# Both ends of an attention block over an image are re-ordered, and in even plain steps the output tiles are spread out

### Which function is being tuned?

```python
def reference(x, wq, wk, wv, dwq, dwk, dwv, scale, ln1_w, ln1_b, ln2_w, ln2_b):   # x: (4, 192, 64, 64) f32
    def _ref(x):
        x_norm = _layernorm_c(x, ln1_w, ln1_b)                 # over the 192 channels of each pixel
        q = _dwconv3x3(_conv1x1(x_norm, wq), dwq)
        k = _dwconv3x3(_conv1x1(x_norm, wk), dwk)
        v = _dwconv3x3(_conv1x1(x_norm, wv), dwv)
        q, k, v = (a.reshape(B, 8, 24, 4096) for a in (q, k, v))
        q = q / jnp.maximum(jnp.linalg.norm(q, axis=-1, keepdims=True), EPS_NORM)
        k = k / jnp.maximum(jnp.linalg.norm(k, axis=-1, keepdims=True), EPS_NORM)
        attn = jax.nn.softmax(jnp.einsum('bndl,bnel->bnde', q, k) * scale[None], axis=-1)   # 24 x 24 a head
        out = jnp.einsum('bnde,bnel->bndl', attn, v).reshape(B, C, H, W)
        return _layernorm_c(out, ln2_w, ln2_b)
    return x + _ref(_gn(x))                                     # _gn: group norm, 32 groups of 6 channels
```

### What does the change do?

The diff is shown whole. `EVEN` orders PE and ACT in even steps that hold no softmax; only steps 6 and 10 have output tiles in it. At the start the load for the statistics of chunk 6 moves behind the first copies of planes. Stages 1 to 3 of a group norm move in front of the statistics and the first taps of their step on DVE. At the end one output tile moves into step 15, one in front of the attention transposes; the sums of squares of the last four chunks go from POOL to DVE; the last pair's six half tiles are grouped so that the first of its chunks is whole after two tiles of three, each with its own evacuation; and `dk` gets a buffer of its own.

```diff
@@ -60,7 +60,7 @@
     return d + 7 if 4 <= d + 7 < CH else None
 
 
-EVEN = "o0 o1 o2 d0 var d1 T0 d2 T1 c0 ovar T2 c1 c2 mean gram c3"
+EVEN = "d0 var d1 T0 d2 o0 T1 o1 c0 T2 o2 c1 c2 ovar mean gram c3"
 ODD = "gm d0 var d1 gv T0 d2 ovar T1 c0 T2 c1 c2 mean gram c3 c4"
 SOFT = "n d0 rk var d1 at T0 d2 o0 T1 o1 c0 T2 o2 c1 mean c2 ovar gram c3"
 ORDERS = {
@@ -69,9 +69,9 @@
     -1: "c0 mean c1 c2 var@2 c3 c4",
     0: "d0 d1 T0 d2 T1 c0 T2 c1 c2 mean gram c3",
     CH - 2: "d0 d1 T0 d2 T1 T2",
-    CH - 1: "d0 gram@14 d1 T0 d2 T1 T2 gram",
-    CH: "n o0@10 rk o1@10 at o2@10",
-    CH + 1: "o0@12 ovar@10 o1@12 ovar@11 o2@12 o0@14 ovar@12 o1@14 ovar@13 o2@14 ovar@14 ovar@15",
+    CH - 1: "d0 gram@14 d1 T0 d2 o0@10 T1 T2 gram",
+    CH: "n o1@10 rk o2@10 at",
+    CH + 1: "o0@12 ovar@10 o1@12 ovar@11 o2@12 o0@14 ovar@12 o1@14 ovar@13 ovar@14 o2@14 ovar@15",
 }
 
 
@@ -186,7 +186,7 @@
         ow = sb("ow", [128, 2, G3, HN])
         osq = sb("osq", [128, 2, N])
         rstd2 = sb("rstd2", [128, HN])
-        dk = osq[0:32, 1, 0:384].rearrange("p (u c) -> p u c", u=12)
+        dk = sb("dk", [32, 12, 32])
 
         slot = [ctx.enter_context(nc.psum_tensor(f"slot{i}", [128, N], F32)) for i in range(3)]
         stat = ctx.enter_context(nc.psum_tensor("stat", [128, HN], F32))
@@ -220,7 +220,7 @@
         attn_done = sem("attn_done"); sm_step = sem("sm_step")
         xr_in = [sem("xr_in0"), sem("xr_in1")]
         xr_late = [sem(f"xr_late{i}") for i in range(4)];
-        o_mm = sem("o_mm"); o_done = sem("o_done"); ow_last = sem("ow_last"); x3_in = [sem(f"x3_in{g}") for g in range(3)]; osum_half = sem("osum_half"); osum_done = sem("osum_done"); ovar_done = sem("ovar_done")
+        o_mm = sem("o_mm"); o_done = sem("o_done"); o_copied = sem("o_copied"); sq_half = sem("sq_half"); x3_in = [sem(f"x3_in{g}") for g in range(3)]; osum_half = sem("osum_half"); osum_done = sem("osum_done"); ovar_done = sem("ovar_done")
         ln2_step = sem("ln2_step"); r2_done = sem("r2_done"); fin_done = sem("fin_done")
         fin_half = sem("fin_half")
         stored = [sem("stored0"), sem("stored1")]
@@ -238,6 +238,13 @@
         def square_of(q, g):
 
             return late_sq[:, (q - LATE_OUT) // 2, g] if q >= LATE_OUT else osq[:, min(g, 1)]
+
+        def last_banks(g):
+
+            return (((0, 0), (0, 1)), ((0, 2), (1, 2)), ((1, 0), (1, 1)))[g]
+
+        def last_square(i, g):
+            return late_sq[:, 1, 0:G3].rearrange("p a (i n) -> p i a n", i=2)[:, i, g]
 
         def out_rstd(q):
             return {11: rstd[:, :], 12: gsum, 14: rstd[:, :], 15: gsum}.get(q, rstd2[:, :])
@@ -288,6 +295,10 @@
             if at < 0:
                 return setup_act, 2
             what, n, c = RING[at]
+            if what == "o" and c == CH - 6 and n == 2:
+                return o_copied, 1
+            if what == "o" and c == LATE_OUT and n == 2:
+                return o_copied, 2
             return {"o": (o_done, out_n(c, n)), "d": (devac_done, c * NQ + n + 1),
                     "T": (tevac_done, c * NQ + n + 1), "c": (evac_done, conv_n(c, n))}[what]
 
@@ -380,13 +391,15 @@
                             sp.wait_ge(dw_done, NQ * (e - 1) + t + 1)
                         sp.wait_ge(evac_done, conv_n(e, t))
                         replicate(e, t, EARLY if e % 4 < 3 else EARLY + LATE)
+                    if t == NQ - 1 and d == -1:
+                        load_stats(6)
                     if t == 0 and d >= 0 and stats_of(d + 1):
                         load_stats(stats_of(d + 1))
                 if in_range(e) and e % 4 < 3:
                     for t in range(NQ):
                         sp.wait_ge(evac_done, conv_n(e + 1, t))
                         replicate(e, t, LATE)
-                if d < 0:
+                if d in (-3, -1):
                     load_stats(stats_of(d + 1))
                 if 4 <= d + 4 < CH:
                     load_z(d + 4)
@@ -484,10 +497,6 @@
                     sum_g(d + 3)
                 if out and soft_at(d):
                     sum_out(d - 4)
-            sum_out(LATE_OUT)
-            pool.wait_ge(o_done, out_n(CH - 2, 1))
-            late = square_of(CH - 2, 0)
-            nc.gpsimd.tensor_tensor(late, late, square_of(CH - 2, 1), ALU.add).then_inc(osum_half, 1)
 
         @block.scalar
         def _(act):
@@ -643,10 +652,15 @@
                 act.wait_ge(o_mm, out_n(q, g))
                 if 0 < q < LATE_OUT:
                     act.wait_ge(fin_done, q)
-                if q == CH - 2 and g == 2:
+                if q == CH - 2:
+                    last_evacuate(g, ps)
+                    return
+                if g == 2 and q >= CH - 6:
+                    if q < LATE_OUT:
+                        act.wait_ge(osum_half, q // 2 + 1)
                     nc.scalar.activation(square_of(q, g), ps[:, :], ACT.Square).then_inc(o_done, 1)
                     nc.scalar.activation(out_pair(q)[:, :, g], ps[:, :].rearrange("p (i n) -> p i n", i=2), ACT.Copy,
-                                         scale=vec[:, g, 2:3]).then_inc(ow_last, 1)
+                                         scale=vec[:, g, 2:3]).then_inc(o_copied, 1)
                     return
                 nc.scalar.activation(out_pair(q)[:, :, g], ps[:, :].rearrange("p (i n) -> p i n", i=2), ACT.Copy,
                                      scale=vec[:, g, 2:3])
@@ -655,6 +669,17 @@
                 if q < LATE_OUT and g == 2:
                     act.wait_ge(osum_half, q // 2 + 1)
                 nc.scalar.activation(square_of(q, g), ps[:, :], ACT.Square).then_inc(o_done, 1)
+
+            def last_evacuate(g, ps):
+
+                banks = last_banks(g)
+                for n, (i, gg) in enumerate(banks):
+                    last = nc.scalar.activation(last_square(i, gg), ps[:, HN * n:HN * n + HN], ACT.Square)
+                last.then_inc(o_done, 1)
+                for n, (i, gg) in enumerate(banks):
+                    last = nc.scalar.activation(out_pair(CH - 2)[:, i, gg], ps[:, HN * n:HN * n + HN], ACT.Copy,
+                                                scale=vec[:, gg, 2:3])
+                last.then_inc(o_copied, 1)
 
             def depth_evacuate(tok):
                 _, t, c = tok
@@ -864,10 +889,17 @@
                 if 0 <= at < len(split_taps(d)):
                     split_tap(*split_taps(d)[at])
 
+            def copied(q):
+
+                if q < CH - 6:
+                    dve.wait_ge(o_done, out_n(q - q % 2, 2))
+                else:
+                    dve.wait_ge(o_copied, {10: 1, 11: 1, 12: 2, 13: 2, 14: 4, 15: 5}[q])
+
             def scale_output(q):
                 ob, factor = out_pair(q - q % 2)[:, q % 2], out_rstd(q)
                 dve.wait_ge(r2_done, q + 1)
-                dve.wait_ge(o_done, out_n(q - q % 2, 2))
+                copied(q)
                 nc.vector.tensor_tensor(ob, ob, spread(factor), ALU.mult).then_inc(fin_half, 1)
 
             def add_residual(q):
@@ -906,6 +939,14 @@
                     dve.wait_ge(osum_half, q // 2 + 1)
                 nc.vector.tensor_tensor(first, first, square_of(q, g), ALU.add).then_inc(osum_half if g == 1 else osum_done, 1)
 
+            def add_last_squares(i):
+
+                dve.wait_ge(o_done, out_n(CH - 2, 1 + i))
+                first = last_square(i, 0)
+                nc.vector.tensor_tensor(first, first, last_square(i, 1), ALU.add).then_inc(sq_half, 1)
+                dve.wait_ge(sq_half, i + 1)
+                nc.vector.tensor_tensor(first, first, last_square(i, 2), ALU.add).then_inc(osum_done, 1)
+
             def softmax(b, stage):
                 if stage == 0:
                     dve.wait_ge(norm_done, (b + 1) * NQ * 4)
@@ -915,11 +956,9 @@
                     nc.vector.tensor_scalar(ns32[:, :], nrm, 1e-24, None, ALU.max).then_inc(ns_done, 1)
                 elif stage == 2:
                     dve.wait_ge(rn_done, b + 1)
-                    if b > 0:
-                        dve.wait_ge(osum_done, min(2 * b, 5))
                     col = rn[:, :].rearrange("p (u o) -> p u o", o=1).to_broadcast([32, 12, 32])
                     eye = ident[0:32, 0:32].rearrange("p (o c) -> p o c", o=1).to_broadcast([32, 12, 32])
-                    nc.vector.tensor_tensor(dk, col, eye, ALU.mult).then_inc(dk_done, 1)
+                    nc.vector.tensor_tensor(dk[:, :, :], col, eye, ALU.mult).then_inc(dk_done, 1)
                 elif stage == 3:
                     dve.wait_ge(rk_mm, b + 1)
                     nc.vector.tensor_tensor(qs[:, :], q_col, scl[:, :], ALU.mult).then_inc(sm_step, 1)
@@ -1005,23 +1044,21 @@
                 else:
                     if ln:
                         sum_squares(d + 2)
+                    if gn:
+                        for stage in range(1, 4):
+                            group_norm((d + 3) // 4, stage)
                     if stats_of(d):
                         statistics(stats_of(d))
                     tap_pair(d, 0)
                 if gn_at(d + 1):
```

(51 more changed lines are left out.)

### What did one profiled run look like?

The page is one execution under the profiler, slowest core; times in us unless marked ns, Lnnn a source line. Parts: engine busy times, 40 slices in busy tenths (PEclk is TensorE's granted clock), DMA queues, the critical chain, the costliest instruction groups (busy, mean ns, idle before and its releaser), DMA issues.

```text
span 666.7 us, 10990 instructions
## 1 busy us (share of the span) xinstructions
PE 617.3 (93%) x4084; PEld 328.5 (49%) x4084; DVE 478.6 (72%) x527; ACT 433.1 (65%) x940; POOL 97.8 (15%) x97
## 2 busy tenths in 40 slices
PE   2897899999999989999999999999999999998962
PEld 1632556555555345455556345455556355675210
DVE  2674488687957669649996669549886569398586
ACT  1446385958584956859594866859494876766661
POOL 3000020302030502122020312022020310000040
PEclk9679899999999999999999999999999999999995
DMA  9427886769648686379858565378538455674175
GB/s 200 68 47 156 172 191 159 148 148 190 151 94 174 133 205 163 85 194 209 212 120 203 103 163 165 87 195 214 141 85 212 94 131 159 168 209 110 28 187 145
DMA packets 86428, 100.33 MB, mean 150 GB/s; under 512 B 13604, under 2 KB 63336, under 8 KB 86376
## 3 DMA queue, kind: packets, MB, share of 16 engines
q1 hardware_dynamic: 85680, 99.19, 63.6%
q10 hardware_dynamic: 696, 0.45, 0.3%
HBM read 35.11 MB, written 12.58 MB: 72 GB/s over the span
## 4 chain that ended last, share of the span: by engine, by line
PE 76%; DVE 10%; ACT 5%; issue 3%; DMA 2%; SPq 2%; POOL 0%; ACTq 0%; DVEq 0%; POOLq 0%
PE slot L1129 23%; PE slot L1144 20%; PE stat L1111 7%; PE slot L1158 6%; PE slot L1187 6%; PE gs L1170 5%; PE slot L1123 3%; PE slot L1191 3%; DMA qkT<-in_L_conv_wv_dram 2%; DVE z L831 1%; SPq L361 1%; DVE vt L831 1%; DVE xs L831 1%; ACT Yq L597 1%; PE slot L1064 1%
## 5 line engine op out<-in xcount | busy, mean ns | idle before, releaser
L1144 PE MATMUL slot<-P,wdw 128*64 128x256 f32 x1536 | 178.8, 387 | 3.0 <-issue 3.0
L1129 PE MATMUL slot<-z,wT 64*128 64x512 f32 x768 | 178.9, 604 | 1.1 <-DVE z L823 0.7
L831 DVE SCALAR_TENSOR_TENSOR vt<-Yv,dw_v,vt 128x1024 f32<-128x1024 f32 x120 | 168.6, 1405 | 1.8
L1144 PEld LDWEIGHTS slot<-P,wdw 128*64 128x64 f32 x1536 | 108.6, 138 | 72.8 <-issue 24.2
L666 ACT ACTIVATE acc<-slot 128x1024 f32<-128x1024 f32 x48 | 49.3, 1026 | 102.2 <-PE slot L1144 102.2
L1129 PEld LDWEIGHTS slot<-z,wT 64*128 64x128 f32 x768 | 70.6, 187 | 84.8 <-issue 82.0
L831 DVE SCALAR_TENSOR_TENSOR vs<-Yv,dw_v,vs 128x1024 f32<-128x1024 f32 x56 | 71.6, 1278 | 10.6 <-ACT Yv L626 10.6
L472 POOL TENSOR_TENSOR gsum<-z 128x512 f32<-128x512 f32 x13 | 27.5, 2112 | 308.2 <-ACT z L531 308.2
L637 ACT ACTIVATE acc<-acc 128x256 f32<-128x256 f32 x168 | 68.0, 426 | 0.0
L597 ACT ACTIVATE Yq<-slot,bias 128x512 f32<-128x512 f32 x96 | 60.8, 693 | 0.0
L1158 PEld LDWEIGHTS slot<-ident,acc 128*128 128x128 f32 x384 | 41.9, 141 | 23.2 <-issue 22.1
(11 more groups left out here) (176 smaller groups left out, 661.7 us busy)
## 6 DMA issues: line engine op xcount, KB each, us to landing
P<-Yq SPq DMA_DIRECT2D x384, 132.0 KB, 3.2
z<-in_x_dram SPq DMA_DIRECT2D x30, 384.0 KB, 5.7
xr<-in_x_dram SPq DMA_DIRECT2D x26, 384.0 KB, 7.1
xs<-in_x_dram SPq DMA_DIRECT2D x24, 384.0 KB, 5.7
out_dram<-xr SPq DMA_DIRECT2D x24, 384.0 KB, 5.9
qkT<-in_x_dram SPq DMA_DIRECT2D x4, 384.0 KB, 6.5
out_dram<-qkT SPq DMA_DIRECT2D x4, 384.0 KB, 4.2
xr<-in_x_dram SPq DMA_DIRECT2D x6, 128.0 KB, 11.1
```

The source lines that it names most:

```text
L831: nc.vector.scalar_tensor_tensor(out=o, in0=src, scalar=wcol, in1=o, op0=ALU.mult, op1=ALU.add).then_inc(done if n == ROUNDS else step, 1)
L1129: last = nc.tensor.matmul(dst[:, HN * j:HN * j + HN], wT[half(j), g, 128 * t:128 * t + 128], zb[half(j), g, :], start=(g == 0), stop=(g == ...
L1144: last = nc.tensor.matmul(dst[64 * i:64 * i + 64, PX * p:PX * p + PX], wdw[:, NG * t + g, dd, :], P3[:, t, g, :].rearrange("p (a e) -> p a ...
```

### How fast was the old version?

| | before |
|---|---|
| time, median of 3 runs | 668.98 us (668.2 to 670.78) |
| the profiled execution's own time | 668.42 us |
| its span | 666.7 us |
| PE busy | 617.3 us (93%) |
| DVE busy | 478.6 us (72%) |
| ACT busy | 433.1 us (65%) |
| POOL busy | 97.8 us (15%) |
| PE in the chain that ended last | 76% |
| PE busy from 0 to 60 us | 41.8 us |
| PE busy from 260 to 380 us | 120.0 us |
| PE busy from 600 to 667 us | 45.4 us |

### What was expected?

PE was taken to bound the middle, DVE in turns with PE and ACT the end. 668.98 - 5 (group norm) - 3 (head) + 1 (end) + 1.5 (spread) gave near 663.5 us, range 658.5 to 668.

### Did it help?

The edit cost 2.6% of the run time.

The changed kernel takes 685.32 us (median of 5 runs, 683.62 to 689.11) against 668.98 us; the ratio is 1.0256, with a 95% interval of 1.023 to 1.0281. It is slower by 16.3 us.

The account below looks back on a forecast made before the run.

Parts of the forecast that it names:

- The spread of the output tiles: Steps 6 and 10: removes no wait, delays o2; taps, finish and centring slip against the next `var`; loss 1.5 us.
- The slower ending: DVE held at o2 loses 5 us each in steps 6, 10; last tile at half clock 3.5; near 674; slower 0.08.
- Group norm: Middle: PE's 4.8 and 1.0 us waits for group sums should nearly vanish with stages 1 to 3 in front; gain 5.
- The head: Start: plane copies issued ahead of the statistics load remove PE's 3.0 us wait at the first depthwise tile; gain 3.
- The end: End: DVE takes over 3.8 us of adds, the last chunk's sum comes late, the last tile waits; loss 1 us.

### Why was the prediction wrong?

The forecast was 663.5 us, faster; the kernel takes 685.32 us. The main cause is one string, the order of the even steps without softmax, of which steps 6 and 10 have output tiles (o0 to o2): these tiles stand so late that what needs them, the sum over the output squares (`ovar`) above all, reaches the end of the step, and work for the next chunk that stands in order behind it on GpSimd, ScalarE and VectorE keeps TensorE waiting. With the old string and all else of the change the kernel takes 669.44 us, so it is worth 15.9 us; with the tiles spread between the depthwise tiles instead, and `ovar` at its old place, 670.18 us, so it is their lateness and not their being spread.

Step by step:

- **The spread of the output tiles: a loss of 1.5 us was forecast for two steps. Measured 15.9 us.** This is the step that failed. The forecast said that the spread removes no wait, which holds, and that VectorE's taps, held until the last output tile o2 has read their buffer, would push the scaling and the centring of chunks against the next variance sum (`var`). VectorE was held, 14.71 us in step 6. But the forecast followed one engine. It left out that GpSimd adds the output squares ahead of the next chunk's group sum (3.29 us of waiting at the mean of the next chunk, `mean`, in each of steps 6 and 10), that `ovar` and `mean` had become neighbours in one bank, which ScalarE frees late, and that TensorE's clock can fall to its lower level after such a wait (products of 4.48 us instead of 2.88 in step 6, but 2.88 in step 10). These waits lie behind one another: with GpSimd's order mended alone the kernel took 680.9 us, with the taps moved alone 680.7, with both 681.2, since the bank's wait of 2.75 to 3.03 us in each step stood behind both; with the products put into that wait as well, 676.5. Of the 7 us then left, its trace shows 5.7 us from step 5 to step 11, among them 1.7 us of waiting at `var` in each of steps 7 and 11 and 1.35 us at `mean` in step 7. The slower ending that the forecast named, at 674 us, put 10 us on these two steps through VectorE's hold alone: a part of the mechanism, and too small as well. GpSimd's group sum, whose input was ready at 298.7 us, started at 310.24 us, behind an add that waited for o2. The Trainium skill states on the page "PSUM — Partial Sum Buffer", section "Engine vs sequencer instructions": "ScalarE/VectorE/GpSimdE queues are strict FIFO." The trace agrees.
- **Group norm: 5 us forecast back, none of the wait was removed.** The change put the first stages of an image's group norm on VectorE ahead of the statistics and the first taps. They did end the wait at `var`: in step 5 TensorE no longer stands there for 3.17 us. It stands 3.24 us at `ovar` instead, the next sum into the same bank, because stage 4, which reads the second group sum, was left behind four pairs of taps. The rows of step 5 in the kernel before (timeline, PE), then in the changed kernel (DVE and PE):

```profile
247.82 1.54 PE L1111 MATMUL stat<-sq,mean_bd 128*128 128x512 f32 x2 [3.17 <-DVE gm L778]
249.29 4.87 PE L1144 MATMUL slot<-P,wdw 128*64 128x256 f32 x32
```

```profile
242.31 0.16 DVE L812 TENSOR_TENSOR gm<-mv,gm 128x3 f32<-128x3 f32 x1
...
254.88 0.15 DVE L815 TENSOR_REDUCE gm<-stat 128x1 f32<-128x4 f32 x1
...
247.01 0.39 PE L1149 MATMUL stat<-gm,gmat 128*128 128x4 f32 x2
...
255.18 2.05 PE L1154 MATMUL stat<-osq,mean_bd 128*128 128x512 f32 x2 [3.24 <-DVE gm L815]
```

  The group sum is there at 247.4 us and is read at 254.88. All waits of this kind together were 4.8 us and are 4.7. What step 5 gains or loses beside that is the clock behind the wait: the profile after loses 1.4 us over it, where the sum takes 2.05 us instead of 1.10; the profile of the run with the old string and the tile of step 15 put back loses 1.2 us in the same way; one run loses nothing, and the other six gain 1.5 to 1.6 us, which the kernel before had lost in its own profile (1.54 and 4.87 us in the rows above, instead of 1.10 and 3.67). The further 1.0 us was put in the middle by mistake: it belongs to the first image, near 22 us, which the change does not touch.
- **The head: 3 us forecast, 2.0 measured** in the profile after at the products of step 0 (1.5 to 4.5 in the profiles of the other eight runs, which have the same head). The wait of 3.0 us at the first depthwise tile is gone. The mechanism was right, and the size is within what the profiles differ among themselves.
- **The end: a loss of 1 us forecast, about 6 measured.** With the old even order the changed kernel is 5.5 us ahead of the kernel before at step 14 and ends 0.3 us behind it, a loss of 5.8 us; in the profiles of the other runs with the same end it is 4.3 to 8.6. The term was right in kind and too small, and it left out step 15, which holds 3.4 of the 5.8: the output tile there puts ScalarE's 2.1 us of emptying ahead of the last transposes, which the last products wait for. With that tile back in its old place step 15 loses nothing, and the kernel took 667.1 us against 669.4, likely a gain, though the intervals overlap. Of what was described, the rows of the end in the changed kernel (timeline, PE) show this: the sum for chunk 14 now comes after VectorE's pass over chunk 13, the last output tile stands behind it, and the sum for chunk 15 follows with a second wait.

```profile
666.09 2.08 PE L1154 MATMUL stat<-Yq,mean_bd 128*128 128x512 f32 x2 [5.67 <-DVE Yq L948]
668.10 3.30 PE L1246 MATMUL slot<-xs,attn_t 128*64 128x512 f32 x8
...
675.90 2.08 PE L1154 MATMUL stat<-Yq,mean_bd 128*128 128x512 f32 x2 [2.64 <-DVE Yq L948]
```

  TensorE waits 5.67 and 2.64 us, and after the first wait the first eight matmuls of the last tile take 3.30 us instead of 1.94. VectorE's passes are indeed no longer slowed by GpSimd (1.76 us each), but that gain did not shorten the end.

The forecast would have missed without the spread too: its other three terms give 662 us, and the kernel with the old string takes 669.44, since group norm gave nothing and the end cost more than the head brought.

What stays open: between the profile after and that of the old string there are 20.3 us at the end, of which the four steps around the output tiles make 12.8; by the medians the string is worth 15.9. The rest between the profiles lies in the head (1.7), step 5 (3.0) and the end (2.8), in part in stretches at the lower clock, which differ from run to run and were not isolated. How much of the 15.9 us belongs to `ovar` standing next to `mean` and how much to o2 being late was not separated: both runs that brought the time back moved the two together. That VectorE's full step is all that is left at 676.5 us is argued from the traces; the run that was to show it, with the scaling moved into the next step, took 681.8 us, as GpSimd's group sum there then kept TensorE waiting for 3.71 us.

### What carries over to other kernels?

Before a piece of work is moved later on one engine, list everything that waits for its result on every other engine, and what stands in program order behind each of those: the cost is paid there, by work that never needed the result. A bank that two results share, one after the other, ties its second writer to the reader of the first; keep other work between them, and when a wait on it is removed, look at the next writer of the same bank. And mending the wait that the trace names gives back only the difference to the next wait behind it, so an experiment that removes the common cause (here the lateness) says more than one that removes a single wait.

### What did the runs show of the hardware?

- A wait of 3 us on TensorE can cost more than itself. With GpSimd's order and the taps both mended, `mean` and the products of step 6 took 1.60 and 4.05 us after 3.02 us of waiting, with 0.91 of the full clock granted between 300 and 320 us; without the wait, in the kernel before, 1.13 and 2.88 us at 1.00. That is about 1.6 us on top of 3. It did not happen each time: in step 10 of the changed kernel, after 3.29 us, the two took 1.12 and 2.88 us, and after the 3.24 us of step 5 the next three operations took 2.05, 1.91 and 4.03 us in the changed kernel and 1.10, 1.04 and 2.85 in six of the eight other runs.
- GpSimd's add of 1.27 us took 7.54 us when it started under VectorE's taps in two alternating chains, which ran back to back, and finished only after they had ended. Where the taps were one chain, each waiting for the one before, both engines went on, at 2.13 us for an add and 1.9 us for a tap instead of 1.27 and 1.3. The Trainium skill, on the page "SBUF — State Buffer", section "SBUF: two separate sides", says that the port pair shared by VectorE and GpSimd is an exclusive lock, taken for a whole instruction, and that a VectorE operation with two SBUF inputs competes for it with a GpSimd operation that reads SBUF. The 7.54 us fit that; that the lock and not something else held the add through a whole row of taps is not shown here by itself.
